# Block-sparse attention with exponentials by head: a ring of three score banks, three banks for the maxima, and the scores and values of a step each in one piece

## The edit

The three score banks 0 to 2 form a ring over heads: head h of step q goes to bank (4q + h) mod 3, with one exponential for each head and one semaphore that counts them. Bank 3 becomes a third bank for slots of the maximum. In a step TensorE issues both pairs of scores one after the other, then two slots, then the whole values of the step before, then the remaining slots. The second pair of scores waits until the first head of the same step has had its exponential, since its second head takes that bank. The number of slots, matmuls and maxima is the same.

```diff
--- before.py
+++ after.py
@@ -33,10 +33,11 @@
 SCALE = HEAD_DIM ** -0.5
 SHIFT = 64.0
 MAX_SLOTS = HH * STEPS
-R0_MAX, R1_MAX = MAX_SLOTS // 2, MAX_SLOTS // 2
-R0_FIRST, R0_ROUND = R0_MAX + 1, R0_MAX + 5
+WORK_BANKS, SCORE_BANKS = 3, 3
+MAX_EACH = MAX_SLOTS // WORK_BANKS
+R0_FIRST, R0_ROUND = MAX_EACH + 1, MAX_EACH + 5
 R0_BEFORE = R0_FIRST - 2
-R1_ROUND = R1_MAX
+UNIT_EXPS = 4 * UNIT_STEPS
 PAIRS = HH // 2
 BLOCKS_OF_64 = TOKENS // BLOCK
 ROWS = 3 * HEAD_DIM
@@ -66,16 +67,16 @@
 
 def max_part(i):
     pair, j = divmod(i, 2 * STEPS)
-    return (pair, j // 2, j % 2, j % 2) if j < 4 else (pair, j - 2, None, j % 2)
+    return (pair, j // 2, j % 2, i % WORK_BANKS) if j < 4 else (pair, j - 2, None, i % WORK_BANKS)
 
 
 def work0_uses(ahead, what, j=0):
 
     def maxima(step):
 
-        return -(-TAKEN_BY[step + 1] // 2) if ahead else 0
+        return -(-TAKEN_BY[step + 1] // WORK_BANKS) if ahead else 0
     shift = int(bool(ahead))
-    return {"prior_out1": maxima(PRIOR_OUT_AT + j) + j + 1, "shift": R0_MAX + 3, "out0": maxima(OUT_AT + j) + shift + j + 3, "out1": j + 5}[what]
+    return {"prior_out1": maxima(PRIOR_OUT_AT + j) + j + 1, "shift": MAX_EACH + 3, "out0": maxima(OUT_AT + j) + shift + j + 3, "out1": j + 5}[what]
 
 
 def need(engine, sem, value):
@@ -105,9 +106,9 @@
         stats, stats3 = sb("stats", [P, HALF, 6]), sb("stats3", [P, HALF, 6])
         var_eps, var_eps3, halves_neg = (sb(name, [P, HALF]) for name in ("var_eps", "var_eps3", "halves_neg"))
         ps = ctx.enter_context(nc.psum_tensor("banks", [P, 8, 512], f32))
-        ST = [ps[:, 0:2, :], ps[:, 2:4, :]]
+        ST = [ps[:, i, :] for i in range(SCORE_BANKS)]
         PO = ps[:, 4:6, :]
-        WORK = [ps[:, 6, :], ps[:, 7, :]]
+        WORK = [ps[:, i, :] for i in (6, 7, 3)]
 
         mv2, rs2 = sb("mv2", [P, HALF, 2]), sb("rs2", [P, HALF])
 
@@ -223,9 +224,9 @@
         qk_stored, v_stored = sems("qk_stored", 2), sems("v_stored", 2)
 
         stack_in, v_in, m_in = [sems(f"stack_in{i}_", 2) for i in range(2)], sems("v_in", 2), sems("m_in", 2)
-        st_full, exped, pv_done = sems("st_full", 2), sems("exped", 2), sems("pv_done", 3)
+        st_full, exped, pv_done = sems("st_full", 2), sem("exped"), sems("pv_done", 3)
         ot_full, rcp_made = sem("ot_full"), sem("rcp_made")
-        work_full, work_used = sems("work_full", 2), sems("work_used", 2)
+        work_full, work_used = sems("work_full", WORK_BANKS), sems("work_used", WORK_BANKS)
         dve_step, att_free = sem("dve_step"), sems("att_free", 2)
 
         late_consts, xw_in = sem("late_consts"), sem("xw_in")
@@ -325,7 +326,7 @@
         class Uses:
 
             def __init__(self, base, ahead_of=0):
-                self.base, self.n, self.ahead_of = base, [0, 0], ahead_of
+                self.base, self.n, self.ahead_of = base, [0] * WORK_BANKS, ahead_of
 
             def next(self, bank):
                 self.n[bank] += 1
@@ -538,7 +539,7 @@
                 for g in range(2):
                     if again:
 
-                        sp.wait_ge(exped[1], UNIT_STEPS * (2 * b + hf - 2) + STEPS * (g + 1))
+                        sp.wait_ge(exped, UNIT_EXPS * (2 * b + hf - 2) + 4 * STEPS * (g + 1))
                         for e in range(2):
                             two = slice(64 * e + ROWS, 64 * e + BOTH)
                             sp.dma_start(Qst[hf][two, e, 2 * g:2 * g + 2, :], Qst[hf][64 * e:64 * e + 2, 1 - e, 2 * g:2 * g + 2, :]).then_inc(shift_clear[hf][g], 16)
@@ -729,7 +730,8 @@
                 n = 2 * b + hf
 
                 dve.wait_ge(work_used[0], uses.base[0] + uses.n[0])
-                dve.wait_ge(work_used[1], uses.base[1] + uses.n[1])
+                for r in range(1, WORK_BANKS):
+                    dve.wait_ge(work_used[r], uses.base[r] + uses.n[r])
                 nc.vector.tensor_tensor(mx[:, :, 0:2], mx[:, :, 0:2], mx[:, :, BLOCKS_OF_64:BLOCKS_OF_64 + 2], ALU.max).then_inc(dve_step, 1)
                 dve.wait_ge(dve_step, 3 * n + 1)
                 hi, lo = (mm[:, 64 * k:64 * k + 64].rearrange("p (j s) -> p j s", s=BLOCKS_OF_64) for k in range(2))
@@ -765,7 +767,7 @@
                                             rcp[:].unsqueeze(3).broadcast_to([P, HALF, 4, HEAD_DIM]), ALU.mult).then_inc(work_used[0], 1)
 
             def first():
-                uses = Uses([0, 0])
+                uses = Uses([0] * WORK_BANKS)
                 for i in range(MAX_SLOTS):
                     max_slot(uses, i)
                 shift(uses, 0, 0)
@@ -777,7 +779,7 @@
 
             def unit(b, hf, ahead, prior):
                 R = 2 * b + hf
-                uses = Uses([R0_BEFORE + R0_ROUND * R, R1_MAX + R1_ROUND * R])
+                uses = Uses([R0_BEFORE + R0_ROUND * R] + [MAX_EACH + MAX_EACH * R] * (WORK_BANKS - 1))
                 if not prior:
                     uses.n[0] = 2
                 for q in range(UNIT_STEPS + 1):
@@ -1028,8 +1030,9 @@
                         act.wait_ge(st_full[p], UNIT_STEPS * R + q + 1)
                         if p == 0:
                             act.wait_ge(pv_done[q % 3], UNIT_STEPS // 3 * R + q // 3)
-                        nc.scalar.activation(probs[q % 3][:, 2 * p:2 * p + 2, 0:width], ST[p][:, :, 0:width],
-                                             ACT.Exp, scale=SCALE).then_inc(exped[p], 1)
+                        for h in (2 * p, 2 * p + 1):
+                            nc.scalar.activation(probs[q % 3][:, h, 0:width], ST[(4 * q + h) % SCORE_BANKS][:, 0:width],
+                                                 ACT.Exp, scale=SCALE).then_inc(exped, 1)
                     if q == 0 and prior:
                         copy_out(*prior, 1)
                     if q == STEPS:
@@ -1045,7 +1048,7 @@
                     nc.scalar.activation(KcT[:, m, :], ps[:, m, 0:BATCH * KEYS], ACT.Identity, bias=xb_sb[:, CHUNKS + m:CHUNKS + m + 1]).then_inc(kc_kept, 1)
                 act.wait_ge(gv_made, 3)
                 for m in range(CHUNKS):
-                    nc.scalar.copy(G[:, m, :], ps[:, 2 + m, 0:BATCH * KEYS])
+                    nc.scalar.copy(G[:, m, :], ps[:, 2 - m, 0:BATCH * KEYS])
                 nc.scalar.copy(g0[:], ps[0:1, 0, 0:BATCH * KEYS]).then_inc(gv_kept, 1)
 
             rounds(act, first, unit)
@@ -1200,9 +1203,12 @@
             def scores(b, hf, q, p):
                 R = 2 * b + hf
                 g, step = divmod(q, STEPS)
-                wait_apart(pe, exped[p], UNIT_STEPS * R + q)
+                at = 4 * q + 2 * p
+                before = UNIT_EXPS * R + at - (SCORE_BANKS - 2)
+                if not isinstance(before, int) or before > 0:
+                    wait_apart(pe, exped, before)
                 t = max(step - 1, 0)
-                heads = [(Kst[hf][rows, 2 * g + p, :], Qst[hf][rows, k, 2 * g + p, :], ST[p][:, k, :])
+                heads = [(Kst[hf][rows, 2 * g + p, :], Qst[hf][rows, k, 2 * g + p, :], ST[(at + k) % SCORE_BANKS])
                          for k, rows in enumerate((slice(0, BOTH), slice(64, 64 + BOTH)))]
                 for K, Q, S in heads:
                     for half in range(2):
@@ -1226,8 +1232,7 @@
                     pe.wait_ge(v_in[hf], 48 * (b + 1))
                 if step == 0:
                     pe.wait_ge(ot_full, 2 * R + g)
-                for p in range(2):
-                    pe.wait_ge(exped[p], UNIT_STEPS * R + q + 1)
+                pe.wait_ge(exped, UNIT_EXPS * R + 4 * q + 4)
                 pr = probs[q % 3]
                 key_tile = max(step - 1, 0)
 
@@ -1286,7 +1291,7 @@
 
                 for m in range(CHUNKS):
                     for c in range(CHUNKS):
-                        last = nc.tensor.matmul(ps[:, 2 + m, 0:BATCH * KEYS], xw[0][:, c, P * m:P * m + P], KcT[:, c, :], start=(c == 0), stop=(c == 1))
+                        last = nc.tensor.matmul(ps[:, 2 - m, 0:BATCH * KEYS], xw[0][:, c, P * m:P * m + P], KcT[:, c, :], start=(c == 0), stop=(c == 1))
                     if m < CHUNKS - 1:
                         yield
                 last.then_inc(gv_made, 1)
@@ -1297,7 +1302,7 @@
                 yield
 
             def first():
-                uses = Uses([0, 0], ahead_of=1)
+                uses = Uses([0] * WORK_BANKS, ahead_of=1)
                 others = keys_and_values()
                 for i in range(MAX_SLOTS):
                     if i in (0, MAX_SLOTS // 2):
@@ -1312,7 +1317,7 @@
 
             def unit(b, hf, ahead, prior):
                 R = 2 * b + hf
-                uses = Uses([R0_BEFORE + R0_ROUND * R, R1_MAX + R1_ROUND * R], ahead_of=1)
+                uses = Uses([R0_BEFORE + R0_ROUND * R] + [MAX_EACH + MAX_EACH * R] * (WORK_BANKS - 1), ahead_of=1)
                 if not prior:
                     uses.n[0] = 2
                 pe.wait_ge(m_in[hf], 64 * (b + 1))
@@ -1330,14 +1335,12 @@
 
                     if q < UNIT_STEPS:
                         scores(b, hf, q, 0)
-                    more()
-                    if q < UNIT_STEPS:
```

(4 more changed lines are left out.)

## The program it belongs to

```python
x = x + _L0_attn_ref(_layernorm(x), ...)     # changed part
x = x + _L0_xattn_ref(_layernorm(x), ctx_1024, ...)
x = x + _L0_ffn_ref(_layernorm(x), ...)

# _L0_attn_ref: q, k, v in heads; nb = 16 blocks of 64 tokens
def attend(qx, kx, vx):
    scores = jnp.einsum('bhqd,bhkd->bhqk', qx, kx) * scale
    return jnp.einsum('bhqk,bhkd->bhqd', jax.nn.softmax(scores, axis=-1), vx)
# query blocks 0 and 15: all keys; block 1: key blocks 0,1,2,15; block 14: 0,13,14,15
# inner query block i: key blocks 0, i-1, i, i+1, 15, one softmax over all
```

## Where the time went without the edit

| what | value |
|---|---|
| time, median of 3 (range) | 1072.93 us (1066.18 to 1073.18) |
| profiled execution: own time, span | 1077.69 us, 1076.0 us |
| busy over the span: PE, DVE, ACT | 83%, 62%, 43% |
| 240 to 320 us (attention): PE, DVE, ACT busy | 73.64, 59.84, 39.53 of 80 us, clock 1.00 |
| 560 to 600 us (mostly the last unit): PE, DVE, ACT busy | 34.08, 6.56, 31.20 of 40 us, clock 1.00 |
| 160 to 200 us (mostly the slots ahead of the first unit): PE, DVE busy | 30.87, 27.74 of 40 us, clock 0.66 |
| one maximum over 128x320, VectorE (160 to 540 us) | 490 ns mean, x328 |
| ScalarE waits for scores (L1219, L1211) from 160 to 540 us | 141.0 + 55.0 us |

### Profiler output for the unedited kernel

One profiled execution on the slowest core, in us unless ns is written; L12 is line 12 of the kernel. 1 busy time (PEld: TensorE's weight loads), 2 busy tenths in 40 slices (PEclk: granted clock), 3 DMA queues, 4 the chain that ended last, 5 costly groups with the idle time before them and its releaser, 6 DMA issues.

```text
span 1076.0 us, 31141 instructions
## 1 busy us (share of the span) xinstructions
PE 889.8 (83%) x11038; PEld 596.2 (55%) x11039; DVE 664.4 (62%) x1468; ACT 459.9 (43%) x787; POOL 323.9 (30%) x313
## 2 busy tenths in 40 slices
PE   2998676999998999989898677875299769999992
PEld 1564332444444454544445556765189658888882
DVE  5662476867675767667681266675656526666662
ACT  1331201554544455545558343433144325555551
POOL 4110000010101010100101225453377716677766
PEclk9999795999999999989999765656589979999997
DMA  5648600012121213131300396222243275566652
GB/s 166 190 146 197 216 2 2 25 50 46 45 66 40 57 34 73 35 74 33 75 3 4 99 313 201 92 68 79 100 158 123 107 258 85 100 105 117 114 94 25
DMA packets 106118, 102.66 MB, mean 95 GB/s; under 512 B 12403, under 2 KB 95552, under 8 KB 105872
## 3 DMA queue, kind: packets, MB, share of 16 engines
q1 hardware_dynamic: 90384, 83.65, 27.1%
q0 software_dynamic: 15616, 17.36, 9.0%
HBM read 46.93 MB, written 47.06 MB: 87 GB/s over the span
## 4 chain that ended last, share of the span: by engine, by line
PE 69%; DVE 13%; issue 8%; DMA 3%; POOL 2%; SPq 2%; ACT 2%; DVEq 0%; ACTq 0%; POOLq 0%
PE banks L1448 13%; PE banks L1238 10%; PE banks L1461 6%; PE banks L1191 6%; DVE mx L726 5%; PE banks L1161 4%; PE banks L1187 4%; PE banks L1213 3%; PE banks L1192 3%; PE banks L1388 3%; PE banks L1401 2%; PE banks L1363 2%; PE banks L1428 2%; PE banks L1211 2%; SPq L551 2%
## 5 line engine op out<-in xcount | busy, mean ns | idle before, releaser
L726 DVE TENSOR_REDUCE mx<-banks 128x1 f32<-128x320 f32 (+2 forms) x576 | 290.2, 526 | 97.1 <-PE banks L1192 46.5
L1031 ACT ACTIVATE probs<-banks 128x640 f32<-128x640 f32 (+1 forms) x288 | 213.2, 775 | 216.3 <-PE banks L1219 156.2
L1448 PE MATMUL banks<-xT,w_hi 128*128 128x256 f16 x896 | 160.6, 278 | 3.5 <-ACT xT L1101 1.4
L1238 PE MATMUL banks<-probs,v 128*32 128x128 f32 (+2 forms) x3840 | 153.4, 275 | 2.3 <-issue 1.4
L1448 PE MATMUL banks<-xT,w_lo 128*128 128x256 f16 x448 | 124.3, 278 | 0.0
L386 POOL DMA_DIRECT2D q_stack<-mT x32 | 17.4, 550 | 349.3 <-DVE mT L742 349.1
L1191 PE MATMUL banks<-k_stack,q_stack 128*64 128x128 f16 x768 | 95.7, 247 | 13.3 <-DVE mx L726 7.8
L1238 PEld LDWEIGHTS banks<-probs,v 128*32 128x32 f32 x3840 | 82.6, 110 | 40.3 <-issue 13.8
L1448 PEld LDWEIGHTS banks<-xT,w_hi 128*128 (+1 forms) x896 | 89.1, 99 | 17.4 <-issue 4.9
L1192 PE MATMUL banks<-k_stack,q_stack 128*64 128x192 f16 (+1 forms) x768 | 97.2, 252 | 0.0
L1191 PEld LDWEIGHTS banks<-k_stack,q_stack 128*64 128x64 f16 x768 | 43.5, 108 | 88.4 <-DVE mx L726 36.2
(11 more groups left out here) (185 smaller groups left out, 1545.1 us busy)
## 6 DMA issues: line engine op xcount, KB each, us to landing
slots<-blank SPq DMA_DIRECT2D x10, 1060.0 KB, 14.7
w_raw<-in_w_all SPq DMA_DIRECT2D x9, 768.0 KB, 5.4
k_stack<-qk_parts SPq DMA_DIRECT2D x96, 64.0 KB, 2.2
q_stack<-qk_parts SPq DMA_DIRECT2D x96, 64.0 KB, 2.1
blk_rows<-slots SPq DMA_DIRECT2D x20, 265.0 KB, 3.1
w_raw<-slots SPq DMA_DIRECT2D x20, 265.0 KB, 3.3
v_rows<-v_out SPq DMA_DIRECT2D x16, 272.0 KB, 4.0
v<-v_rows SPq DMA_DIRECT2D x8, 544.0 KB, 4.5
```

The lines of the kernel that those rows point to most:

```text
L726: nc.vector.tensor_reduce(mx[:, pair, col:col + 1], WORK[r][:, 0:width], AX.X, ALU.max).then_inc(work_used[r], 1)
L1031: nc.scalar.activation(probs[q % 3][:, 2 * p:2 * p + 2, 0:width], ST[p][:, :, 0:width], ACT.Exp, scale=SCALE).then_inc(exped[p], 1)
L1238: last = nc.tensor.matmul(PO[32 * k:32 * k + 32, bank, at:at + tokens.stop - tokens.start], V[hf][:, which, key_tile, h * VW:h * VW + 32], ...
L1448: last = nc.tensor.matmul(ps[:, base + r, GROUP * m:GROUP * m + GROUP], w[:, e, which, c, P * m:P * m + P], (x_lo if lo else x_hi)[r][:, c ...
```

## A guess before measuring

TensorE was taken as the bound, busy 73.64 of 80 us. Ordinary steps -4, wide steps +6, last unit +7 and slots ahead of the first unit -3 gave +6 us on 1073: 1079 us, range 1052 to 1110.

## Measured

New time over old: 1.033, so slower.

The changed kernel takes 1108.7 us (1107.72 to 1113.53), the kernel before 1073.06 us beside it. The ratio is 1.033, with a 95% interval of 1.0285 to 1.0378: slower by about 35 us.

The account below looks back on a forecast made before the run.

Parts of the forecast that it names:

- slower by over 1%: Whole kernel: the outcome given the largest chance, 0.42, against 0.33 for within 1% and 0.25 for faster by over 1%.
- The wait between the pairs of scores: Ordinary step: second pair waits for the first head's exponential, starting 0.88 us after the first instead of 0.14; stall 0.74 us.
- Fewer changes between kinds of work (scores, slots, values) save TensorE about 0.13 us each: TensorE in a step: four fewer changes at some 0.13 us each, -0.5 us.
- An ordinary step of 2.85 us, 0.05 less than before: TensorE, step with slots: scores 0.88 + 0.27, slots about 0.9, values 0.8; -4 us over some 77 steps.
- the third slot bank: Steps with slots: a third bank takes away TensorE's short waits for VectorE; no size given.
- Wide steps (512 queries a head) +0.2 each: 28 wide steps lose about 0.2 us each, the output copy on ScalarE in the way in half: +6 us.
- The steps without slots hide the wait behind the sending of the maxima: Steps without slots: the stall hides behind the sending of the maxima, so nothing was added.
- The last unit +7 us: Last unit, no slots: stall and 4 x 0.44 us of exponentials show, about +0.4 us in 18 steps, +7.
- a lower clock as the way to a far slower end: TensorE: its pauses might bring a lower clock and a far slower time; no size or separate chance given.
- The slots ahead of the first unit -3 us: Slots ahead of the first unit: they gain from the third bank, -3 us.
- The strongest way to the other side, a step near VectorE's 2.6 us: 77 steps: TensorE hides more of the stall, saving 0.3 us each, about 1052 us in all; no separate chance.

## Review

### Why the prediction was right on the side and short by 30 us

The change made the kernel slower by 35 us because it put a new wait on TensorE. With three score banks for four heads, the second pair of scores can't start before the first head of the same step has had its exponential, and the new order left no work between the two pairs. In the last unit the pauses also came with a granted clock of about half, and that cost more there than the waits themselves. When two slots were moved into this wait and four score banks were given to the last unit, the kernel went from 1108.7 to 1057.2 us, with the exponentials still by head and the values still in one piece.

The prediction was 1079 us, in a range of 1052 to 1110, with slower by over 1% as the likeliest case at 0.42. The sum was +6 us, the measured difference is +35. The measured 1108.7 us lies 1.3 us inside the range, and that is luck as far as the sum goes: no term of it led there. Its steps in order:

- **The wait between the pairs of scores: right.** Forecast was a start of the second pair 0.88 us after the first; measured 0.90; two pairs with nothing between them start 0.14 us apart in the last unit of the kernel before. The exponential of a head of 320 columns was taken from a slope as 0.44 us, and the chain shows 0.45. The release was guessed at 0.05 us from VectorE's releases and took 0.14.
- **Fewer changes between kinds of work (scores, slots, values) save TensorE about 0.13 us each: right.** In the kernel after, slots behind each other start 0.14 us apart (568.27 to 568.41 us); in the kernel before, the values start 0.26 us after a slot that stands before them (366.49 to 366.75 us). The Trainium skill, TensorEngine Tiling (Array Packing), section "Key Properties", says that "Changing tiling mode (not just tile) drains the TensorE". By that rule, if these pieces (128x64, 50x64 and 128x32 weights) run in modes of their own, a change between them costs more than a repeat, and the trace agrees with 0.26 against 0.14 us.
- **An ordinary step of 2.85 us, 0.05 less than before: near, but on the other side of 2.91.** It took 2.97: the two pairs of scores took 1.23 us where the sum had 1.15, the slots 0.94 where it had 0.9. The prediction's own saving and cost, 2.91 - 0.5 + 0.74, give 3.15 us; to come to 2.85 the third slot bank had to save 0.3 more, which it left without a price (in that step of the kernel before, TensorE waited 0.16 and 0.21 us for maxima of VectorE). In one unit laid beside the same unit of before, the 11 steps from step 2 to 9 and from 11 to 15 cost 0.33 us more in all. A saving of 4 us in seven units became a loss of about 2.
- **Wide steps (512 queries a head) +0.2 each: too small.** In that unit, the first two steps with their output copy took 8.68 us instead of 7.94, the two in the middle 6.63 instead of 5.90. Over 28 wide steps that is about +10 us, not +6.
- **The steps without slots hide the wait behind the sending of the maxima: wrong.** The last three steps of the unit took 7.87 us instead of 7.06, and in seven units that is about 6 us where the sum had nothing.
- **The last unit +7 us: the term that failed.** It took 31.3 us more. I had put down the wait and the exponentials, at full clock. With the pauses the granted clock was 0.52 over the unit instead of 1.00, and the values took 1.44 us a step instead of 0.80. With three matmuls without use, 0.75 us in all, in each pause the same unit ran at 0.99 and took 49.9 us instead of 70.3, though it had more to do: some 20 of the 31 us are the clock. What is left, 49.9 against the 39.0 us of the kernel before, is 10.9 us, of which about 2 are the added matmuls (the second pair starts 1.02 us after the first with them, 0.90 in an ordinary step at full clock). So at full clock the term would be some 9 us by this estimate, near the 7 that I had. The prediction named a lower clock as the way to a far slower end, but put no microseconds on it, and the sum went without.
- **The slots ahead of the first unit -3 us: too small.** The stage up to the first send of maxima became 9.3 us shorter, from 175.4 to 166.1 us. With two slot banks again (and four for the scores) it took 172.9 us, in six executions with three slot banks it took between 165.6 and 167.6, so by this estimate the third bank is worth some 5 to 7 us of it.
- **The strongest way to the other side, a step near VectorE's 2.6 us, did not come,** because nothing could hide the wait. It does come, at 2.65 us, when two slots are put into the wait. The 1052 us that the prediction gave for this way do not follow from its terms either: 0.3 us less in 77 steps, with +6, +7 and -3, give 1060 us on 1073.

The steps of one unit are read from ScalarE's timeline, by the first exponential of steps 0, 2, 9, 11, 15 and of the next unit (steps 0, 1, 9 and 10 are the wide ones, steps 15 to 17 those without slots). The kernel after:

```profile
344.57 1.09 ACT L1034 ACTIVATE probs<-banks 128x512 f32<-128x512 f32 x2 [4.43 <-PE banks L1217]
...
353.25 0.77 ACT L1034 ACTIVATE probs<-banks 128x320 f32<-128x320 f32 x2 [1.12 <-PE banks L1225]
...
376.73 2.29 ACT L1034 ACTIVATE probs<-banks 128x512 f32<-128x512 f32 x4 [1.71 <-PE banks L1217]
...
383.36 0.77 ACT L1034 ACTIVATE probs<-banks 128x320 f32<-128x320 f32 x2 [1.13 <-PE banks L1225]
...
395.66 0.77 ACT L1034 ACTIVATE probs<-banks 128x320 f32<-128x320 f32 x2 [1.15 <-PE banks L1225]
...
403.53 0.60 ACT L1034 ACTIVATE probs<-banks 128x512 f32<-128x512 f32 x1 [1.04 <-PE banks L1217]
```

The kernel before:

```profile
346.82 2.09 ACT L1031 ACTIVATE probs<-banks 128x1024 f32<-128x1024 f32 x2 [4.37 <-PE banks L1211]
...
354.76 1.49 ACT L1031 ACTIVATE probs<-banks 128x640 f32<-128x640 f32 x2 [1.22 <-PE banks L1219]
...
378.08 1.94 ACT L1031 ACTIVATE probs<-banks 128x1024 f32<-128x1024 f32 x2 [1.71 <-PE banks L1211]
...
383.98 1.47 ACT L1031 ACTIVATE probs<-banks 128x640 f32<-128x640 f32 x2 [0.99 <-PE banks L1219]
...
396.11 1.30 ACT L1031 ACTIVATE probs<-banks 128x640 f32<-128x640 f32 x2 [1.33 <-PE banks L1219]
...
403.17 1.02 ACT L1031 ACTIVATE probs<-banks 128x1024 f32<-128x1024 f32 x1 [1.67 <-PE banks L1211]
```

The unit grew from 56.35 to 58.96 us, by 2.6; seven times that is the 18.3 us of the seven units.

Two rivals were tried. Twice as many exponentials on ScalarE are not the cause: with four score banks and all exponentials by head the last unit took 40.5 us, against 39.0 before. The values in one piece are not the cause in the changed kernel either, since they were still in one piece where a step took 2.65 us. But with only two slot banks they hold VectorE up: the kernel with four score banks and two for slots stayed at 2.91 us a step, though its wait was gone. So this order needs the third slot bank, and that bank was taken from the scores, where its loss made the wait.

What stays open is the cross-attention, which no edit touched. It was 8.2 us shorter in the profiled execution after than in the one before, at a mean clock of 0.65 against 0.59. Since one and the same kernel showed 141.8 and 133.5 us in two executions, at 0.61 and 0.67, I can't say how much of the 8.2 us belongs to the change.

### What to carry to other kernels

A ring with fewer banks than a step uses makes one step wait for itself: count which earlier use of a bank each piece waits for, and put independent work between the piece that fills the ring and the one that needs a bank back. Price each stretch with its own mix of work, the last one above all, where the work that used to fill the pauses has run out. If a change adds pauses on TensorE to such a stretch, forecast its time at both levels of the clock, with a chance for each.

### What the runs showed of the hardware

- The granted clock fell to 0.50 and stayed there for 60 us of a unit in which TensorE paused for some 0.6 us in each step; a step of scores and values took 2.97 us there. In the seven units before, where slots are part of the step, the same wait in each step left the clock at 1.00 from 240 to 320 us. Three matmuls without use, 0.75 us in all, in each pause of the last unit brought it back to 0.99 and saved 20.4 us. The Trainium skill, TensorE: Matmul & The Clock Gate, section "What's actually happening", describes two states, 1.2 and 2.4 GHz, set by how busy the array has been. The trace agrees: the same values took 1.44 us at 0.50 and 0.80 at 1.00.
- TensorE started 0.14 us after the end of an exponential that it had waited for, and 0.04 us after a maximum of VectorE.
- Stages that no edit touched vary with the granted clock: 133.5 us at 0.67 and 141.8 at 0.61 for the cross-attention of one and the same kernel.
